# Graph-attention logits computed with the edges on the partitions, in a four-layer graph network

## The edit

The leaky ReLU is written as `0.2 z + 0.8 relu(z)`. The gather swaps its operands: the one-hot matrix is stationary and the queries move, so edges lie on the partitions (two chunks of 128) and features along the columns. ScalarE applies ReLU while it copies the gathered sum to SBUF. VectorE multiplies by `0.8 a`, broadcast over the partitions, and sums over the 32 features of each head. The linear part is computed per node, not per edge: four-column products of the turned group with `w_att` (`W_lin` times `0.2 a`, summed by head), collected in a bank and copied once for a range of groups. For each half of the batches one product with `both` gathers that linear part, and two products with the identity turn the summed rows, all into the same bank. The copy of the queries moves from VectorE to ScalarE. The small preparations of `a` move too.

```diff
+NODE_SETS = [(0, HALF - 1), (HALF, G - 4), (G - 3, G - 1)]
...
+        rows_e = OT[:, 8 * E:10 * E].rearrange("p (c x) -> p c x", c=2)
+        node_att = OT[:, 24 * E:24 * E + B * HEADS]
...
-            pool.wait_ge(s_bis, 1)
-            gp.memset(apad[:, :], 0.0).then_inc(x2["padded"], 1)
-            pool.wait_ge(x2["padded"], 1)
-            gp.tensor_copy(apad[:, 124:128], a_blk[:, :]).then_inc(x2["padded"], 1)
...
-                if k == 3:
-                    did(v.tensor_scalar(a_blk[:, :], head_mask[:, :], c("att"), None, ALU.mult))
+                if k == 43:
+                    need(did(v.tensor_tensor(zup[:, :], m("wlin"), att_row[:, :], ALU.mult)))
+                    did(v.tensor_reduce(hot[:, 0:HEADS], zup[:, :].rearrange("p (h d) -> p h d", d=DH), AX.X, ALU.add))
+                if k == 44:
+                    need(n[0])
+                    v.tensor_scalar(w_att[:, :], hot[:, 0:HEADS], SLOPE / (1.0 - SLOPE), None, ALU.mult
+                                    ).then_inc(g2["weights"], 1)
...
+                if k == 11:
+                    did(v.tensor_scalar(att_row[:, :], bank[4][:, 3 * D:4 * D], 1.0 - SLOPE, None, ALU.mult))
...
                 if part == 0:
                     dve.wait_ge(s_ln, 1)
-                    dve.wait_ge(g2["logit"], (k + 1) * HALF)
+                    dve.wait_ge(x2["rows"], k + 1)
...
-                if t - L2A - 2 in range(G):
-                    g = t - L2A - 2
-                    dve.wait_ge(g2["proj"], g + 1)
-                    if g >= 2:
-                        dve.wait_ge(g2["gath"], g - 1)
-                    v.tensor_copy(qs[g % 2], bank[5][:, :]).then_inc(g2["q_copied"], 1)
                 if t - L2A - 3 in range(G):
                     g = t - L2A - 3
-                    dve.wait_ge(g2["gath_copied"], g + 1)
-                    v.scalar_tensor_tensor(out=wide[g % 2][:, :], in0=wide[g % 2][:, :], scalar=SLOPE,
-                                           in1=wide[g % 2][:, :], op0=ALU.mult, op1=ALU.max).then_inc(g2["lrelu"], 1)
+                    w = wide[g % 2][:, :]
+                    dve.wait_ge(g2["relu"], g + 1)
+                    link(v.tensor_tensor(w.rearrange("p (x d) -> p x d", d=D), w.rearrange("p (x d) -> p x d", d=D),
+                                         att_row[:, :].unsqueeze(1).to_broadcast([N, 2 * TPG, D]), ALU.mult))
+                    v.tensor_reduce(rows_e[:, :, g * TPG * HEADS:(g + 1) * TPG * HEADS],
+                                    w.rearrange("p (c x d) -> p c x d", c=2, d=DH), AX.X, ALU.add
+                                    ).then_inc(g2["logit"], 1)
...
                     act.wait_ge(g2["tr"], g + 1)
                     if g >= 2:
                         act.wait_ge(g2["proj"], g - 1)
+                    if g >= 2:
+                        act.wait_ge(g2["node"], g - 1)
                     a.activation(feed[g % 2][:, :], bank[4][:, :], ACT.Copy).then_inc(g2["tr_copied"], 1)
                 if t - L2A - 2 in range(G):
                     g = t - L2A - 2
                     act.wait_ge(g2["proj"], g + 1)
+                    if g >= 2:
+                        act.wait_ge(g2["gath"], g - 1)
+                    a.activation(qs[g % 2], bank[5][:, :], ACT.Copy).then_inc(g2["q_copied"], 1)
                     a.activation(group(V2, g), bank[6][:, :], ACT.Copy).then_inc(g2["v_copied"], 1)
...
-                        ins = a.activation(wide[g % 2][:, k * GW:(k + 1) * GW], half_bank[:, :], ACT.Copy)
-                    ins.then_inc(g2["gath_copied"], 1)
+                        ins = a.activation(wide[g % 2][:, k * GW:(k + 1) * GW], half_bank[:, :], ACT.Relu)
+                    ins.then_inc(g2["relu"], 1)
+                    for first, last in NODE_SETS:
+                        if g == last:
+                            cols = slice(first * TPG * HEADS, (last + 1) * TPG * HEADS)
+                            act.wait_ge(g2["node"], g + 1)
+                            a.activation(node_att[:, cols], bank[node_bank(g)][:, cols], ACT.Copy
+                                         ).then_inc(g2["node_copied"], 1)
...
                 if t_ - L2A - 3 in range(G):
                     g = t_ - L2A - 3
+                    if g == 0:
+                        pe.wait_ge(f1["hid_relu"], G)
+                        pe.wait_ge(g2["weights"], 1)
+                    if g == HALF:
+                        pe.wait_ge(f1["added"], G)
+                    if g == NODE_SETS[2][0]:
+                        pe.wait_ge(x2["read"], 1)
+                    for k, b in enumerate(rows(g)):
+                        ins = t.matmul(bank[node_bank(g)][:, b * HEADS:(b + 1) * HEADS], feed[g % 2][:, k * N:(k + 1) * N], w_att[:, :],
+                                       start=True, stop=True)
+                    ins.then_inc(g2["node"], 1)
                     pe.wait_ge(g2["q_copied"], g + 1)
                     if g:
-                        pe.wait_ge(g2["gath_copied"], g)
+                        pe.wait_ge(g2["relu"], g)
                     else:
                         pe.wait_ge(f1["u"], 1)
-                    for k in range(TPG):
-                        ins = t.matmul((bank[7], bank[0])[k // 2][:, (k % 2) * E:(k % 2 + 1) * E],
-                                       qs[g % 2][:, k * D:(k + 1) * D], both[:, :], start=True, stop=True)
+                    for k in range(2):
+                        ins = t.matmul((bank[7], bank[0])[k][:, :], both[:, k * N:(k + 1) * N], qs[g % 2],
+                                       start=True, stop=True)
                     ins.then_inc(g2["gath"], 1)
-                if t_ - L2A - 4 in range(G):
-                    g = t_ - L2A - 4
-                    pe.wait_ge(g2["lrelu"], g + 1)
-                    if g == 0:
-                        pe.wait_ge(x2["padded"], 2)
-                        pe.wait_ge(f1["hid_relu"], G)
-                    if g == HALF:
-                        pe.wait_ge(x2["read"], 1)
-                    for k, b in enumerate(rows(g)):
-                        i = b % (B // 2)
-                        ins = t.matmul(bank[1][:, 0:E], apad[:, 124 - i * HEADS:252 - i * HEADS],
-                                       wide[g % 2][:, k * E:(k + 1) * E], start=(i == 0), stop=(i == B // 2 - 1))
-                    ins.then_inc(g2["logit"], 1)
+                for k in range(2):
+                    if t_ == L2A + 3 + HALF * (k + 1):
+                        pe.wait_ge(g2["logit"], (k + 1) * HALF)
+                        pe.wait_ge(g2["node_copied"], 1 + 2 * k)
+                        t.matmul(bank[1][:, 0:E], node_att[:, k * N:(k + 1) * N], both[:, :], start=True, stop=False)
+                        for ch in range(2):
+                            ins = t.matmul(bank[1][:, ch * N:(ch + 1) * N], rows_e[:, ch, k * N:(k + 1) * N], ident,
+                                           start=False, stop=(ch == 1))
+                        ins.then_inc(x2["rows"], 1)
```

More of the change, by code:

```diff
@@ L189, in build @@
         far_b = sb("far_b", E)
-        a_blk = sb("a_blk", HEADS)
+        att_row = sb("att_row", D)
+        w_att = sb("w_att", HEADS)
         le, pr, scf, scb = [OT[:, k * 2 * E:(k + 1) * 2 * E].rearrange("p (c e) -> p c e", c=2) for k in range(4)]
+        rows_e = OT[:, 8 * E:10 * E].rearrange("p (c x) -> p c x", c=2)
+        node_att = OT[:, 24 * E:24 * E + B * HEADS]
         attn = OT[:, 10 * E:12 * E].rearrange("p (c e) -> p c e", c=2)
@@ L206, in build @@
         wide2 = [OT[:, 16 * E + h * 2 * GW:16 * E + (h + 1) * 2 * GW] for h in range(2)]
-        apad = edge_idx
         bsum = sb("bsum", 4 * SKIPS)
@@ L241, in build @@
         f1 = stage_sems("l1", "w_sum w_centred turned turned_copied lin lin_copied ready u normed hid hid_relu val val_copied res added")
-        g2 = stage_sems("l2a", "normed tr tr_copied proj q_copied v_copied gath gath_copied lrelu logit")
-        x2 = stage_sems("softmax", "padded read exp_in exp attn turned copied")
+        g2 = stage_sems("l2a", "normed tr tr_copied proj q_copied v_copied gath weights node node_copied relu logit")
+        x2 = stage_sems("softmax", "rows read exp_in exp attn turned copied")
         h2 = stage_sems("l2b", "vals weighted agg agg_copied res added")
@@ L309, in lin_bank, with node_bank @@
             return (6, 7, 1, 2, 3, 4, 5)[g % 7]
+        def node_bank(g):
+            return 3 if NODE_SETS[1][0] <= g <= NODE_SETS[1][1] else 1
         def vals_bank(g):
@@ L1635, in edges @@
                     turn_col(bank[4][:, N:2 * N], c("bg0"))
+                    turn_col(bank[4][:, 3 * N:4 * N], c("att"))
                 if k == 10:
@@ L1865, in _ @@
                         pe.wait_ge(x2["attn"], k + 1)
-                        pe.wait_ge(f1["val_copied"] if k == 0 else g2["gath_copied"], G)
+                        pe.wait_ge(f1["val_copied"] if k == 0 else g2["relu"], G)
                         for ch in range(2):
@@ L1876, in _ @@
                         pe.wait_ge(f1["added"], G)
```

(3 more changed lines are left out.)

## The program it belongs to

```python
Xq = (H @ W_lin.T).reshape(bt, n, h, dh)
Xv = (H @ W_val.T).reshape(bt, n, h, dh)
Qs = Xq[:, src]
Kt = Xq[:, dst]
e = einsum('behd,hd->beh', leaky_relu(Qs + Kt, 0.2), a)
e = e + log(A0[src, dst] + EPS)[None, :, None]
# softmax of e over the edges with the same src -> attn
Y = segment_sum(attn[..., None] * Xv[:, dst], src)
return Y @ W_out.T
```

## The kernel as it stood

| | |
|---|---|
| median of three runs | 1193.22 us (1192.99 to 1194.65) |
| the profiled execution | 1195.62 us, span 1193.9 us |
| TensorE busy (matmul / weight load) | 1024.5 us, 86% / 768.8 us, 64% |
| VectorE busy | 890.3 us, 75% |
| ScalarE busy | 613.0 us, 51% |
| GpSimd busy | 259.0 us, 22% |
| chain that ended last | TensorE 52%, VectorE 32%, ScalarE 8%, issue 6% |
| mean granted TensorE clock | 0.974 |

### Profiler output for the unedited kernel

The page is one execution under the profiler, slowest core; times in us unless marked ns, Lnnn a source line. Parts: engine busy times, 40 slices in busy tenths (PEclk is TensorE's granted clock), DMA queues, the critical chain, the costliest instruction groups (busy, mean ns, idle before and its releaser), DMA issues.

```text
span 1193.9 us, 17786 instructions
## 1 busy us (share of the span) xinstructions
PE 1024.5 (86%) x4559; PEld 768.8 (64%) x4559; DVE 890.3 (75%) x3856; ACT 613.0 (51%) x1931; POOL 259.0 (22%) x796
## 2 busy tenths in 40 slices
PE   5888777777778867596799999999999999999996
PEld 3666666666666533275688988778744445668885
DVE  6999988888888989999687565876544435455776
ACT  2433333333334979674784331215696546556555
POOL 6444444444443120200000000000000000000396
PEclk9999999999999989898799999999999999999998
DMA  5000000000000000000100000000000000000013
GB/s 170 1 1 1 2 1 2 2 1 2 1 1 1 1 1 1 0 2 1 71 2 1 1 1 1 1 1 1 1 0 1 1 0 1 1 1 0 2 52 90
DMA packets 11670, 12.50 MB, mean 10 GB/s; under 512 B 688, under 2 KB 9136, under 8 KB 11312
## 3 DMA queue, kind: packets, MB, share of 16 engines
q1 hardware_dynamic: 11568, 11.37, 3.2%
HBM read 7.17 MB, written 4.19 MB: 10 GB/s over the span
## 4 chain that ended last, share of the span: by engine, by line
PE 52%; DVE 32%; ACT 8%; issue 6%; POOL 1%; DVEq 1%; ACTq 0%; POOLq 0%
PE bank L1988 13%; PE bank L1996 9%; PE bank L1612 6%; DVE RT L557 4%; DVE sm L557 3%; PE bank L1860 2%; PE bank L1847 2%; ACT OT L1555 2%; DVE sm L747 2%; PE bank L1898 2%; PE bank L1886 2%; DVE scr L552 2%; ACT H L1384 2%; PE bank L1933 1%; PE bank L1836 1%
## 5 line engine op out<-in xcount | busy, mean ns | idle before, releaser
L1612 PE MATMUL bank<-RT 128*128 128x128 f32 (+62 forms) x504 | 173.0, 441 | 77.2 <-DVE RT L557 74.4
L1612 PEld LDWEIGHTS bank<-RT 128*128 128x128 f32 x504 | 126.7, 311 | 126.0 <-DVE RT L557 123.8
L1988 PE MATMUL bank<-H,wih_sb 128*128 128x256 f32 (+2 forms) x624 | 203.0, 474 | 2.1 <-ACT OT L1555 2.1
L1555 ACT ACTIVATE OT<-bank,bsum 128x256 f32<-128x256 f32 (+2 forms) x312 | 150.7, 566 | 92.6 <-PE bank L1996 77.2
L1988 PEld LDWEIGHTS bank<-H,wih_sb 128*128 128x128 f32 x624 | 117.3, 190 | 79.2 <-issue 49.0
L1341 ACT ACTIVATE colw<-buf,mt 128x1 f32<-128x1 f32 x126 | 37.1, 294 | 177.3 <-POOL mt L432 177.3
L495 POOL TENSOR_TENSOR lnt<-stx 128x16 f32<-128x16 f32 x3 | 1.0, 337 | 548.6 <-DVE stx L1257 548.6
L1996 PE MATMUL bank<-OT,whh_sb 128*128 128x256 f32 (+2 forms) x384 | 113.8, 439 | 3.7 <-DVE OT L1246 3.7
L1996 PEld LDWEIGHTS bank<-OT,whh_sb 128*128 128x128 f32 x384 | 72.0, 190 | 39.1 <-issue 13.6
L1612 PE MATMUL bank<-RT,buf 128*128 128x127 f32 (+62 forms) x252 | 84.7, 434 | 0.5 <-DVE buf L557 0.4
L1234 DVE TENSOR_TENSOR OT<-OT 128x256 f32<-128x256 f32 (+2 forms) x48 | 23.8, 496 | 73.3 <-ACT OT L1555 73.3
(11 more groups left out here) (504 smaller groups left out, 2472.9 us busy)
## 6 DMA issues: line engine op xcount, KB each, us to landing
out<-X SPq DMA_DIRECT2D x16, 256.0 KB, 2.3
wih_sb<-wih SPq DMA_DIRECT2D x1, 1024.0 KB, 5.0
whh_sb<-whh SPq DMA_DIRECT2D x1, 1024.0 KB, 7.1
mat<-mats SPq DMA_DIRECT2D x1, 704.0 KB, 4.7
adj_sb<-adj SPq DMA_DIRECT2D x1, 64.0 KB, 2.0
adjT_sb<-adj_t SPq DMA_DIRECT2D x1, 64.0 KB, 1.9
X<-x SPq DMA_DIRECT2D x4, 0.5 KB, 10.4
col<-cols SPq DMA_DIRECT2D x1, 23.0 KB, 1.8
```

The source lines that it names most:

```text
L1555: ins = a.activation(cut(to, w), cut(gate_bank(w, h, j), w), GATE_FN[j], bias=bsum[:, 4 * (w - 1) + j:4 * (w - 1) + j + 1])
L1612: return t.matmul(dst, column.to_broadcast([N, N]), sel, start=True, stop=True)
L1988: ins = t.matmul(cut(gate_bank(w, h, j), w), wih_sb[:, w - 1, j * D:(j + 1) * D], x_in, start=(w < SKIPS or i == 0 or j in (0, 2)), stop=( ...
```

## Forecast, written ahead of the run

The prediction took TensorE to bound the stage, with a ring through VectorE setting the period after the change. Gains of 9.5 and 3.6 us less about 1 made net 12: 1181 us, range 1175 to 1188.

## Timing with the edit

Run time stayed within half a per cent, down by 0.49%.

The kernel with the change takes 1188.55 us (median of five, 1186.81 to 1189.1) against 1194.25 us (median of five); the ratio is 0.9951, with a 95% interval of 0.9936 to 0.9965. It is faster by 5.7 us; 12 were forecast, and the range began at 1175 and ended at 1188. The profiled executions differ by 7.1 us (spans of 1193.9 and 1186.8).

The account below looks back on a forecast made before the run.

Parts of the forecast that it names:

- TensorE bounds the stage, and the change takes work from it: Third layer's first phase, steady part: TensorE has no gap at 5.68 us a group; the change removes 1.73 of logit products.
- Four-column products at 0.4 us a group: New linear-part products on TensorE: four a group put at 0.4 us, just under the 0.44 of four 128-column turns.
- The gather at 1.72 us, by products of the same shape elsewhere: Gather on TensorE: keeps 1,024 output columns a group; two 128x512 products cost about 1.72 us, like two later ones.
- A ring over two groups through VectorE, period 4.75 us: Steady part: VectorE normalises group g+4 only after reducing group g; 9.5 us for two groups, so about 4.75 each, not 4.4.
- Ten undisturbed groups at 0.95 us, 9.5 us: Third layer's first phase: ten groups without side work each gain 0.95 us, 9.5 in sum.
- The four steps of the softmax gain nothing: Four steps with the first softmax: it adds some 2.2 us each to VectorE, so they gain nothing.
- The tail, 3.6 us: Last three groups, shared with the next phase at 6.9 us each: gain about 1.2 each, 3.6 in all.
- The new products of the two halves cost 1 us: New products for each half of the batches: cost about 1 us in all.
- The rival of a fallen clock: TensorE idles between groups, its granted clock stays low over half of them: about 1200 us; slower was given 0.04.

## Looking back

### Why the prediction was wrong

The direction was right, and the forecast gain of 12 us was twice the measured 5.7. Point by point:

- **TensorE bounds the stage, and the change takes work from it: right.** The stage is the third layer's first phase up to the second softmax. In the undisturbed part a group of four batches cost TensorE 5.68 us before without a gap and costs 4.83 after. In that part the distance between groups, from the start of one gather to the start of the next, went to 4.89 on average.
- **Four-column products at 0.4 us a group: wrong by a factor of two.** They took 0.79 us, eight matmul instructions about 99 ns apart, where four turning products of 128 columns take 0.44. The estimate took turning as the model, but turning a tile is one recorded instruction and a product is two. The right row was the projection: one 128-column product took 0.22 us, and a 4-column one takes 0.20. By the Trainium skill, "TensorE: Matmul & The Clock Gate", section "LDWEIGHTS (loading the stationary operand)", a weight load takes a time set by the columns of the stationary operand; worked out from its P / 1.2 ns, an estimate is 107 ns for 128 columns. The trace bears the rule out and is a little below its figure: the stationary operand had 128 columns in both, and 32 times fewer moving columns saved a tenth.
- **The gather at 1.72 us, by products of the same shape elsewhere: a little low.** It took 1.82, 0.1 us a group. So TensorE needed 4.83 us a group and not 4.4.
- **A ring over two groups through VectorE, period 4.75 us: right as a mechanism, but it weighed little here.** VectorE reduces a group before it normalises a later one, and TensorE turns that one before it gathers the next to be reduced. The forecast had it 0.35 us a group above TensorE's own work; it was 0.05. With the products at 0.79 us TensorE's work (4.83) and the ring (9.77 for two groups) nearly meet, so the period is 4.89. That both bind was shown by leaving three of four of the products out: the distances then alternated between 4.17 and 4.94, and with normalising one step earlier as well all were 4.17.
- **Ten undisturbed groups at 0.95 us, 9.5 us: this step failed most.** Over the first nine of the fifteen distances the change saved 3.2 us, not 8.5. Only six of them gained about 0.8 (one of these 0.55). The first got 0.89 us longer, since before the change the first logit products ran a step later and a step with little work had room, while the four-column products stand ahead of the gather from group 0 on. The second rose to 6.16: a square root of the second layer's norm, which waited for VectorE, stood ahead of ScalarE's copy, and VectorE's own normalising ended 0.3 us later still. The ninth gained nothing, since the new products of the first half (0.87 us) fell there. And group 0 paid 0.75 us more before its first gather. Together 2.4 us.
- **The four steps of the softmax gain nothing: nearly.** They gained 1.9 us (27.7 to 25.8). The 10.44 us of before went, and 9.07 came.
- **The tail, 3.6 us: 4.2.** The last two distances gained 0.85 each, and 2.5 us went behind the last gather, where the logit products of two groups (3.5 us) had stood and the products of the second half (0.87) stand now.
- **The new products of the two halves cost 1 us: 1.7**, and they lie inside the terms above.

The stage so gained 2.4 + 1.9 + 4.2 = 8.5 us, 115.7 to 107.2.

In the profiled executions 1.5 us were lost ahead of the stage, which began at 629.4 us instead of 627.8. TensorE's granted clock was 0.5, which is 1.2 GHz, for 54.6 us up to 605 us there, against 47.8 us before. Work that the change hardly touches lies there. Four edits of the change whose clock was low for the same 47.8 us as before began the stage at 627.9 to 629.1 us. So the clock may hold part of the 1.5 us and the moved preparation of the attention vector another part; how much is not settled. The five executions of the change show the clock as well: the two at a mean granted clock of 0.976 took 1186.8 us, the three at 0.971 to 0.974 took 1188.6 to 1189.1. The profiled executions differ by 7.1 us and the medians by 5.7, since the profiled execution of the kernel before, 1195.62 us, was 1.4 us longer than its median.

**The main cause, outright.** The change took 0.85 us of TensorE's 5.68 us a group, 13.6 us over 16 groups, less 1.7 us for the two halves' products: 11.9 us. The stage gained 8.5 of them. The missing 3.4 us are waits that the change made or made longer, of which 2.0 show as TensorE's idle time (3.6 us in the stage before, 5.6 after); the ends of its products are modelled, so the distances tell more. TensorE's own work asks for a distance of 4.84 us between groups, 5.71 with a half's products and 5.06 in the one step with two turns more. After the change the distances lay 8.0 us above that in all: 1.6 in the second and third (6.16 and 5.13), 0.2 in the alternation of 4.84 and 4.94, and 6.2 in the three at the softmax (9.07, 5.93 and 5.96). Before, they lay 4.8 us above the 5.68 that it asked for then, all in the one of 10.44. About 1.9 us of the 4.8 and 1.8 of the 6.2 are, by an estimate, the half-speed clock behind the stall: what 10.44 and 9.07 hold beyond 5.68 and 4.84 and the recorded waits of 2.9 and 2.4. What lengthened the waits is that VectorE's part rose from 3.03 to 3.56 us a group, and by an estimate to about 5.9 in the steps with the softmax (a third of its 7.0 us more), against 4.83 for TensorE.

- The first kind is VectorE's order: with only normalising moved a step ahead the stage fell from 107.2 to 105.8 us. The same move in the kernel before left all fifteen distances as they were.
- The second is ScalarE's order: a copy that TensorE needed stood behind an instruction that waited for VectorE. At the start it was a square root, idle 3.42 us. With only normalising early the distance there stayed 6.15 us, with only the square root and the exp moved behind the copies it was 5.81, with both 4.84, so 1.3 us needed both moves. At the softmax it was the softmax's exp, idle 3.8 us. Both moves took the distance of 9.06 us there to 4.84, but that was no gain: the wait only moved two steps on.
- The third is what is left after both moves. TensorE waited 2.8 us in one place, to turn the attention weights, and the clock was at half speed for 6.8 us behind it instead of 3.4, so the four distances from the eleventh on took 27.2 us instead of the 26.3 with normalising alone, and the stage was still 105.4 us. TensorE's idle time in that stage was 3.8 us, hardly more than the 3.6 before the change, so what is still missing of the 11.9 us there, 1.6, is of the size of the longer half-speed stretch. Whether the 2.8 us are VectorE's volume or the place of that turn in TensorE's order was not tested.

So moving instructions on the two engines showed 1.8 of the 3.4 us to be order; the account of the other 1.6 is read from the trace alone. By the Trainium skill, "PSUM — Partial Sum Buffer", section "Engine vs sequencer instructions", ScalarE's and VectorE's queues are strictly first in, first out; the trace agrees with it, in that the copy ran only after the exp, though its own data had been ready.

**The rival of a fallen clock** was no part of the miss inside the stage. Around the softmax the granted clock was at 1.2 GHz for 3.4 us (the prediction read 5 for the kernel before), before (from 692.0 us) and after (from 694.3 us), each time when TensorE had stood for 2.4 to 2.9 us. Smaller waits in the steady part left it at 2.4 GHz.

### What to carry to other kernels

When work moves from the engine that bounds a stage to another, list the stage step by step (filling, steady, the steps with side work, the tail), and price each; a gain per group times the number of groups held here for seven of fifteen distances. Price a product with few moving columns by the rows of one with the same stationary size, counting recorded instructions, not by its output. And look, in every engine's order, for an instruction that waits for the newly loaded engine and stands ahead of a copy that the bounding engine needs: moving it is cheap, but measure the whole stage afterwards: a wait of TensorE of 2.4 us that went in one place came back two steps on as one of 2.8 us.

### What the runs showed that was not expected

- A float32 product with a 128 x 128 stationary operand costs 0.20 us with 4 moving columns and 0.22 us with 128.
- A wait for several semaphores was put down to the wrong one. In the run with normalising early, the wait of 2.4 us was put down to normalising, which ended at 693.51 us, because ScalarE's copy had ended 0.1 us before it; moving the exp behind the copies removed the wait, though normalising there still ran at 691.27 to 692.38.
- How long the clock stayed at half speed behind a stall didn't follow from the length of the stall. After 2.4 to 2.9 us it was 3.4 us in five kernels, but 6.8 us (from 703.8 us) after 2.8 us in the kernel with both moves, whose gather took 3.34 us instead of 1.82. After 3.1 us it was 6.8 us with three of the four four-column products left out, and 3.4 us with normalising early as well.
- Three of a group's four four-column products were worth 0.67 us when left out, more than three times 0.20.
